# Sixteen attention iterations in a row, another token order and rows of zeros in a two-layer network kernel

**Profile.** The page is one execution under the profiler, slowest core; times in us unless marked ns, Lnnn a source line. Parts: engine busy times, 40 slices in busy tenths (PEclk is TensorE's granted clock), DMA queues, the critical chain, the costliest instruction groups (busy, mean ns, idle before and its releaser), DMA issues. The chain is left out here.

```text
span 1148.9 us, 23280 instructions
## 1 busy us (share of the span) xinstructions
PE 948.7 (83%) x6922; PEld 585.1 (51%) x6923; DVE 831.6 (72%) x2174; ACT 557.9 (49%) x861; POOL 314.0 (27%) x446
## 2 busy tenths in 40 slices
PE   6699999899989999882878787878788875389993
PEld 4333434344434433222657676767666664268882
DVE  5897999799969989693466868666686654366774
ACT  5206776666757777771544243434344331154441
POOL 5402222122222222240332313233141310223323
PEclk9658999999989999995989899989898996699997
DMA  4510111101110110145000000000000000412210
GB/s 160 192 72 4 36 38 37 40 24 36 36 34 26 35 32 3 29 126 202 10 10 1 29 1 29 1 28 17 11 19 1 19 15 5 166 34 66 68 46 28
DMA packets 30681, 50.69 MB, mean 44 GB/s; under 512 B 7448, under 2 KB 20248, under 8 KB 30192
## 3 DMA queue, kind: packets, MB, share of 16 engines
q1 hardware_dynamic: 27760, 42.51, 11.3%
q0 software_dynamic: 2816, 6.84, 1.7%
HBM read 33.84 MB, written 15.23 MB: 43 GB/s over the span
## 5 line engine op out<-in xcount | busy, mean ns | idle before, releaser
L708 ACT ACTIVATE probs<-ps_score 128x1024 f32<-128x1024 f32 (+3 forms) x384 | 290.6, 814 | 173.6 <-PE ps_score L625 172.3
L730 DVE TENSOR_REDUCE row_max<-ps_ring 128x1 f32<-128x512 f32 (+2 forms) x448 | 265.2, 645 | 36.5 <-PE ps_ring L604 24.7
L604 PE MATMUL ps_ring<-k_rows,q_rows 51*128 51x512 bf16 (+3 forms) x768 | 216.8, 355 | 21.1 <-DVE row_max L730 8.3
L583 POOL TENSOR_SCALAR_AFFINE_SELECT probs<-probs 128x256 f32<-128x256 f32 x256 | 105.2, 417 | 355.3 <-ACT probs L708 352.6
L642 PE MATMUL ps_out<-probs,v_quad 128*16 128x512 f32 (+3 forms) x1536 | 165.5, 504 | 1.2 <-POOL probs L583 0.6
L625 PE MATMUL ps_score<-q_rows,k_rows 53*128 53x512 bf16 (+3 forms) x768 | 151.0, 338 | 15.9 <-issue 7.7
L604 PEld LDWEIGHTS ps_ring<-k_rows,q_rows 51*128 51x128 bf16 x768 | 65.5, 95 | 188.1 <-DVE row_max L730 111.6
L1080 PE MATMUL ps_pair<-x_t,upper_parts 128*128 128x512 f32 x288 | 94.2, 423 | 21.6 <-DVE gated L1304 8.0
L730 DVE TENSOR_REDUCE row_max_late<-ps_ring 128x2 f32<-128x256 f32 (+2 forms) x192 | 103.8, 594 | 6.5 <-PE ps_ring L610 4.9
L610 PE MATMUL ps_ring<-mask 64*128 64x64 bf16 x1024 | 98.1, 197 | 0.0
L610 PEld LDWEIGHTS ps_ring<-mask 64*128 64x128 bf16 x1024 | 84.4, 101 | 24.5 <-issue 7.7
(11 more groups left out here) (184 smaller groups left out, 1548.9 us busy)
## 6 DMA issues: line engine op xcount, KB each, us to landing
qk_parts<-probs SPq DMA_DIRECT2D x8, 768.0 KB, 5.7
expert_rows<-slots SPq DMA_DIRECT2D x40, 128.5 KB, 2.1
sb_e<-in_e SPq DMA_DIRECT2D x2, 2048.0 KB, 11.9
q_rows<-qk_parts SPq DMA_DIRECT2D x32, 96.0 KB
k_rows<-qk_parts SPq DMA_DIRECT2D x32, 96.0 KB
q_rows<-qk_parts SPq DMA_DIRECT2D x32, 64.0 KB
k_rows<-qk_parts SPq DMA_DIRECT2D x32, 64.0 KB
x_g<-in_x SPq DMA_DIRECT2D x8, 256.0 KB, 3.1
```

The lines of the kernel that those rows point to most:

```text
L583: pool.affine_select(out=tile, in_=tile, compare_op=ALU.is_ge, fill=0.0, base=0, pattern=[[0, 2], [1, P]], channel_multiplier=-1).then_inc ...
L604: last = pe.matmul(out, q_rows[u][row(a, 0, MAX_ROWS), pair, qb * P:(qb + 1) * P], k_rows[u][row(a, 0, MAX_ROWS), pair, k0:k0 + nk], start ...
L708: act.activation(probs[:, s % (LAG + 1), 2 * pair:2 * pair + 2, span(s):GROUP], ps_score[:, 2 * pair:2 * pair + 2, span(s):GROUP], ACT.Exp ...
L730: dve.tensor_reduce(out, ps_ring[:, place[1], 0:len(heads) * nk].rearrange("p (m k) -> p m k", k=nk), axis=AX.X, op=ALU.max).then_inc(ring ...
```

**Timings so far.**

- measured, median of 3: 1152.88 us (1152.8 to 1152.9)
- profiled execution, its time: 1150.7 us
- its span: 1148.9 us
- mean granted TensorE clock: 0.909
- PE busy: 948.7 us (83%), 6922 matmuls
- DVE busy: 831.6 us (72%)
- ACT busy: 557.9 us (49%)
- POOL busy: 314.0 us (27%)

**Computes.**

```python
x = L0_attn_x                                   # (4, 1024, 128)
# 1. causal attention, 16 heads of 8, ALiBi slopes
q, k, v = split(x @ W_qkv.T)
scores = q @ k.T * 8**-0.5 - slopes * (key - query); masked where key > query
x = layernorm(x + (softmax(scores) @ v) @ W_o.T)
# 2. ternary FFN: silu(x@w1.T*s1) * (x@w2.T*s2), two 512x512 gelu layers, w3
x = layernorm(x + ffn(x))
# 3. gated scan over the 1024 tokens: h[t] = (1-gate)*h[t-1] + gate*tanh(val@Ws.T+b)
x = layernorm(x + (x + h @ W_o.T + b_o))
# 4. shared geglu expert plus the one of 8 geglu experts with the largest logit x@Wg
x = layernorm(x + shared(x) + expert[argmax(x @ Wg)](x))
```

**Change tried.** Three things. The attention loop is replaced by sixteen written-out iterations, so every wait value is a constant. In TOKEN_STEP, turn3 and route move from the end of a step to the start of the next one; scan_mid moves ahead of norm_mix 3, scan_out behind hid2 0, and hid2 1 into norm_scan. The rows of a head are filled with zeros up to 64 (62 for the row maximum): constant loads bring the zeros and ones once for each buffer, and the load of each iteration brings 3 rows of the slope line where it brought 5.

```diff
--- before.py
+++ after.py
@@ -35,9 +35,10 @@
 AHEAD = 4
 LAG = 2
 PART_ROWS = SLOTS * HDIM
-MAX_ROWS = PART_ROWS + 3
-ROWS = MAX_ROWS + 2
+LINE_ROWS = 3
 HALF = 64
+ROWS = HALF
+MAX_ROWS = ROWS - 2
 CHUNKS = SEQ // GROUP
 STEPS = [(c, kb) for c in range(CHUNKS) for kb in range((c + 1) * GROUP_TILES)]
 NSTEPS = len(STEPS)
@@ -163,17 +164,19 @@
     start = 2.0 ** -0.5
     slopes = np.asarray([start * start ** i for i in range(HEADS)], np.float32)
     line = -(slopes[:, None] * np.arange(SEQ, dtype=np.float32)[None, :]).astype(np.float32)
-    rows = np.ones((HEADS, ROWS - PART_ROWS, SEQ), np.float32)
-    for n in range(3):
+    rows = np.ones((HEADS, LINE_ROWS, SEQ), np.float32)
+    for n in range(LINE_ROWS):
         rows[:, n] = (bf16_bits(line).astype(np.uint32) << 16).view(np.float32)
         line = line - rows[:, n]
+    filler = np.ones((ROWS - PART_ROWS, 2, SEQ), np.float32)
+    filler[LINE_ROWS:MAX_ROWS - PART_ROWS] = 0.0
     r = np.arange(P)
     eye = np.eye(P, dtype=np.float32)
     before = (r[None, :] < r[:, None]).astype(np.float32)
 
     return {
         "key_rows": bf16_bits(rows),
-        "one_rows": bf16_bits(np.ones((3, 2, SEQ))),
+        "one_rows": bf16_bits(filler),
         "mask": bf16_bits(half_masks()),
         "eye": eye,
         "earlier": np.ascontiguousarray(before.T),
@@ -269,7 +272,7 @@
         self.part = self.probs[:, :, :, :].rearrange("p s j n -> p (s j n)").bitcast(BF16)[:, 0:2 * 2 * PARTS * SEQ]
         self.part = self.part.rearrange("p (u w s t) -> p u w s t", u=2, w=2, s=PARTS)
         self.parts_out, self.OUTS = [sem("parts_out0"), sem("parts_out1")], 2 * 16
-        self.const_in, self.CONST_IN = [sem("const_in0"), sem("const_in1")], (4 * 16, 2 * (AHEAD - 1) * 16)
+        self.const_in, self.CONST_IN = [sem("const_in0"), sem("const_in1")], (6 * 16, 4 * (AHEAD - 1) * 16)
         self.heads_in, self.HEADS_IN = [sem(f"heads_in{u}") for u in range(AHEAD)], 2 * (2 * len(RUNS) + 1) * 16
 
     def wait_parts(self, eng):
@@ -293,7 +296,9 @@
         for u in buffers:
             for a in range(2):
                 sp.dma_start(self.queries[u][self.of(a, PART_ROWS, MAX_ROWS), :, :],
-                             self.n.ins["one_rows"]).then_inc(self.const_in[min(buffers)], 16)
+                             self.n.ins["one_rows"][0:MAX_ROWS - PART_ROWS]).then_inc(self.const_in[min(buffers)], 16)
+                sp.dma_start(self.keys[u][self.of(a, PART_ROWS + LINE_ROWS, ROWS), :, :],
+                             self.n.ins["one_rows"][LINE_ROWS:ROWS - PART_ROWS]).then_inc(self.const_in[min(buffers)], 16)
 
     def load(self, sp, i, u):
 
@@ -310,7 +315,7 @@
                     sp.dma_start(rows[u][to, :, :], src).then_inc(self.heads_in[u], 16)
                 first += count
             src = self.n.ins["key_rows"].rearrange("(g r a) n t -> g a n r t", g=QUAD, a=2)[bass.ds(g, 1), a]
-            sp.dma_start(self.keys[u][self.of(a, PART_ROWS, ROWS), :, :],
+            sp.dma_start(self.keys[u][self.of(a, PART_ROWS, PART_ROWS + LINE_ROWS), :, :],
                          src.rearrange("g n r t -> (g n) r t")).then_inc(self.heads_in[u], 16)
 
 
@@ -469,10 +474,7 @@
         def iterations(eng, body):
 
             body(0, 0)
-            with eng.Fori(0, ITERS // AHEAD - 1) as k:
-                for u in range(AHEAD):
-                    body(AHEAD * k + 1 + u, (1 + u) % AHEAD)
-            for i in range(ITERS - AHEAD + 1, ITERS):
+            for i in range(1, ITERS):
                 body(i, i % AHEAD)
 
         def known(i, value):
@@ -823,16 +825,16 @@
 
 
 TOKEN_STEP = (
-    ("norm_down", 0, -1), ("gate0", 0, 0), ("gate0", 1, 0), ("split0", 0, 0), ("norm_down", 1, -1), ("split0", 1, 0),
-    ("gate0", 2, 0), ("gate0", 3, 0), ("gate_s", 0, -2), ("norm_down", 2, -1), ("split0", 2, 0), ("split0", 3, 0),
-    ("gate_s", 1, -2), ("norm_down", 3, -1), ("attn", 0, 1), ("norm_down", 4, -1), ("gate_s", 2, -2),
-    ("gate_s", 3, -2), ("hid1", 0, 0), ("rank", 0, -2), ("norm_down", 5, -1), ("norm_down", 6, -1),
+    ("norm_down", 0, -1), ("gate0", 0, 0), ("turn3", 0, -2), ("gate0", 1, 0), ("split0", 0, 0), ("norm_down", 1, -1),
+    ("split0", 1, 0), ("gate0", 2, 0), ("gate0", 3, 0), ("route", 0, -2), ("gate_s", 0, -2), ("norm_down", 2, -1),
+    ("split0", 2, 0), ("split0", 3, 0), ("gate_s", 1, -2), ("norm_down", 3, -1), ("attn", 0, 1), ("norm_down", 4, -1),
+    ("gate_s", 2, -2), ("gate_s", 3, -2), ("hid1", 0, 0), ("rank", 0, -2), ("norm_down", 5, -1), ("norm_down", 6, -1),
     ("scatter", 0, -2), ("down_s", 0, -2), ("turn2", 0, -1), ("mix", 0, 1), ("norm_mix", 0, 1), ("norm_mix", 1, 1),
-    ("norm_mix", 2, 1), ("hid1", 1, 0), ("scan_in", 0, -1), ("norm_mix", 3, 1), ("norm_mix", 4, 1),
-    ("norm_mix", 5, 1), ("hid1", 2, 0), ("scan_mid", 0, -1), ("norm_mix", 6, 1), ("hid1", 3, 0), ("take", 0, 2),
-    ("scan_out", 0, -1), ("hid2", 0, 0), ("norm_scan", 0, -1), ("norm_scan", 1, -1), ("norm_scan", 2, -1),
+    ("norm_mix", 2, 1), ("hid1", 1, 0), ("scan_in", 0, -1), ("hid1", 2, 0), ("scan_mid", 0, -1), ("norm_mix", 3, 1),
+    ("norm_mix", 4, 1), ("norm_mix", 5, 1), ("norm_mix", 6, 1), ("hid1", 3, 0), ("take", 0, 2), ("hid2", 0, 0),
+    ("scan_out", 0, -1), ("norm_scan", 0, -1), ("norm_scan", 1, -1), ("norm_scan", 2, -1), ("hid2", 1, 0),
     ("turn1", 0, 1), ("norm_scan", 3, -1), ("norm_scan", 4, -1), ("norm_scan", 5, -1), ("norm_scan", 6, -1),
-    ("hid2", 1, 0), ("hid2", 2, 0), ("turn3", 0, -1), ("hid2", 3, 0), ("route", 0, -1), ("down", 0, 0),
+    ("hid2", 2, 0), ("hid2", 3, 0), ("down", 0, 0),
 )
 
 BANK_OF = {"attn": "turn", "turn1": "turn", "turn2": "turn", "turn3": "turn",
```

**Effect.** New time over old: 0.9538, so faster.

The changed kernel takes 1099.8 us, median of 4 runs (1096.84 to 1101.34), against 1152.84 us (1152.01 to 1152.9, 4 runs). The ratio is 0.9538, 95% interval 0.9518 to 0.9559: 53 us faster. Its profiled execution took 1096.84 us, with a span of 1094.8 us and a mean granted clock of 0.931.

What follows compares the result with a forecast made beforehand. Attention was taken as bound by TensorE and VectorE together, the token layers by TensorE waiting in its own instruction order; 1152.9 - 10 - 24 - 4 - 1 = 1114 us, predicted as 1115 us, range 1098 to 1134.

Steps and rivals of the forecast that it cites:

- minus 10 us for the attention loop: Attention: matmuls missing round the loop's restarts near 220 and 332 us, 3 and 7 us, almost all come back written out.
- minus 24 us for waits in the token layers: Token layers: 22 us of the state wait and 10 us of the third turning's wait go, 8 us are lost between gates.
- minus 4 us for the clock there: Token layers: less idling should also keep the clock up, booked at 4 us.
- minus 1 us for the rows of zeros: Start of attention: fuller rows may raise the clock earlier, but VectorE bounds that stretch; minus 1 us.
- 22 us for putting hid2's first tile in front of the scan's output product: Token layers: of the 32.5 us wait for the scan's state, 22 us are won, with hid2 in front and scan_mid earlier.
- 10 us for moving the third turning into the next step: Token layers: the third turning's 12.2 us wait for the normalised rows goes; minus 10 us.
- The loss between the gates: Token layers: turning, copying and routing now stand between the gates, where TensorE follows VectorE closely; plus 8 us.
- The wait of hid2 for ScalarE and GpSimd: Token layers: hid2 directly behind the last hid1 will wait about 1 us each for ScalarE and GpSimd.

Runs made afterwards that it cites:

- the kernel with the scan half of the order: Kernel before with only scan_mid ahead of norm_mix 3, scan_out behind hid2 0, hid2 1 inside norm_scan; turn3 and route unmoved: 1161.75 us against 1150.19 us.

**Why the prediction was right, and where a step missed.**

The prediction forecast 1115 us (1098 to 1134), faster; measured were 1099.8 us, inside the range, 1.8 us above its lower end. It summed minus 10 us for the attention loop, minus 24 us for waits in the token layers, minus 4 us for the clock there and minus 1 us for the rows of zeros, 39 us in all, where the two traces show 54 us. The 15 us between are 7 us of clock, 5 to 6 us of waits and 4 us of attention, less the 1 us for the zeros.

**The main cause is the token order.** With the new order of stages alone the kernel took 1109.5 us against 1150.63 us, 41.1 of the 53 us. It puts other work in front of two products in a row that waited for VectorE: the scan's output product, whose wait for the scan's state fell from 32.5 to 3.0 us, and the third turning, whose wait for the normalised rows fell from 12.2 to 6.9 us. In the token layers the same 1839 matmuls took 471.5 us before and 431.3 us after; 29.5 us of the 40.2 are idle time of TensorE that vanished and 10.7 us are matmuls that ran at a higher granted clock. With the whole change but for the rows of zeros the kernel took 1099.91 us, so order and written-out iterations carry all of the gain that is shown; 2 or 3 us for the zeros are not excluded (ratio 0.956, interval 0.9545 to 0.9575, against 0.9538 with them).

**The waits: right that they go, wrong that they are two separate terms.** The prediction booked 22 us for putting hid2's first tile in front of the scan's output product, and 10 us for moving the third turning into the next step, as if each stood alone. Run alone, the first (with the scan's steps moved as in the whole change) made the kernel 11.6 us slower (1161.75 us against 1150.19) and the second 6.0 us faster (1144.24 us). The wait of TensorE for the scan's state fell from 32.5 to 3.0 us in the first, but the next wait in the same order, for the normalised rows, rose from 12.2 to 38.5 us. Only when the turning has left the step does the first move pay: together they gave 41.1 us. Made together they came near what was booked. In the trace after, the first has 29.5 us less wait for the state and 8.2 us more of hid2 for hid1's results, 21.3 us net where 22 were booked. The second has 5.3 us where 10 were booked, as 6.9 of the 12.2 us are one wait in the last step and stay; what it is worth is that the wait did not become 38.5 us.

**The loss between the gates: wrong, it did not come there.** The prediction added 8 us because turning and routing now stand between the gates, where TensorE follows VectorE closely. In the trace after, the wait of TensorE's matmuls for the gated product is 0.9 us, against 8.0 before; that turning and routing fill just this wait is the likely reading. A loss of 5.7 us came in a place that the prediction did not name: the product behind hid2 now follows hid2 directly and waits for ScalarE. Both together are minus 1.4 us where plus 8 were booked. The wait of hid2 for ScalarE and GpSimd was foreseen: 5.7 and 3.4 us over 8 groups, somewhat under the 1 us each that was said.

**The clock in the token layers: mis-sized, 4 us booked, 10.7 us measured.** Before, the granted clock of the window 640 to 680 us was 0.91 and of the whole stage 0.89; after, it is 1.00 from 586 to 866 us and 0.93 over the stage. Shorter waits gave back twice here: the wait itself, and the matmuls that ran at 1.2 GHz behind it. The 64 matmuls behind the wait for the state took 421 ns in the median before and 275 ns after.

**The loop: right that the restarts cost it, and its size lies between 8 and 14 us.** The prediction took 10 us from the matmuls missing round the two restarts. With the iterations written out alone the kernel took 1141.83 us against 1150.19, minus 8.4 us, and on top of the new token order they gave 9.6 us (1109.5 to 1099.91); in the trace with the iterations written out alone attention ended 13.9 us earlier. At the restarts TensorE stood still for 4.1 and 3.6 us with nothing that the profile shows to wait for, and the other engines waited for it (in 222 to 224 us TensorE was busy 0.31 us, VectorE, ScalarE and GpSimd 0.00). Then the clock was 0.50, for 8 us behind the second one. The written-out iterations showed no stop. The Trainium skill, "Runtime: NRT & Kernel Launch", section "Instruction fetch mechanics", says that a taken branch to a target outside the instruction window must first fetch it, while straight code is fetched ahead. The traces agree: the stops are at the two jumps back, with instruction packets on the DMA queues within 1.5 us of the beginning of each, and nowhere in the written-out iterations. The token layers' own loop jumps back once too, at 726 us, and TensorE was busy 1.83 of the 2 us behind it; its body has some 460 matmuls and that of attention some 1100. That the code's length makes this difference was not tested.

**The rows of zeros: the 1 us booked for an earlier rise of the clock has nothing to do with them.** In the trace after, the clock is 1.00 from 92 us on, where it was 0.56 in 92 to 98 us before; but it is the same with the iterations written out and no zeros, and with nothing changed but the place of the third turning and of the routing in the token order. Alone, the zeros gave 3.4 us (1146.8 against 1150.19 us), in the whole change none that can be shown. Why they gave anything alone is open; no run measured the clock behind each restart over many executions. Their added constant loads are hidden as said, though there are eight of them and not six.

**What to carry to other kernels.**

When an engine waits twice in a row in its own issue order, the first wait can hide the second: here, filling the first with other work took 29.5 us from it and added 26.3 us to the second, until its consumer was moved too. So follow a moved stage to all that waits on its result before booking the wait as won, and try such moves together, since either alone may be worth little or make it slower (11.6 us slower and 6.0 us faster alone, 41.1 us faster together). Before booking a wait at its full sum, look how much of it falls in the last step, where there is nothing left to fill it.

A loop with four iterations of this size in its body cost TensorE 3.5 to 4.1 us at each jump back, with the other engines waiting for it, and the low clock behind it; a loop in the same kernel with less than half as many matmuls in its body cost nothing at its jump. Where straight code is affordable, compare the matmul counts of windows with and without a restart to see what it is worth.

**What the runs showed of the hardware.**

At the start of attention TensorE was busy 5.2 to 6.0 of 6 us in each window from 50 to 86 us of the kernel after, and the granted clock stayed at 0.50 (1.2 GHz) all that time. It rose to 1.00 only after the first float32 products with the values (from 88.7 us) had started beside the bf16 products, and so it did with 53 rows (from 88.5 us, with the iterations written out alone). That these products are the reason was not tested. Two windows of the kernel after:

```profile
50.00:56.00 6.00, 6.00 (x28) 2.20 (x26) 5.97 (x12) 0.00 (x0) 0.00 (x0) 0.50 0.34 88
56.00:62.00 6.00, 5.88 (x26) 2.19 (x26) 6.00 (x12) 0.00 (x0) 0.00 (x0) 0.50 0.24 82
```

The Trainium skill, "TensorE: Matmul & The Clock Gate", section "Part 1: The HAM clock gate (the "warmup" mystery)", says that the clock stands at 1.2 GHz by default and that a busy array is let up to 2.4 GHz. Here it stayed at 1.2 GHz through 36 us in which TensorE was busy 33.4 us; page and measurement differ, and the measurement decides. What this cost was not measured; VectorE was busy 5.2 to 6.0 of 6 us beside it in the same windows.

The length of attention differed by 3.0 us between four kernels whose attention code, with the loop, is the same, each profiled once: its last product started at 512.6 to 515.6 us. The clock behind the second restart differed too: 0.50 over 334 to 342 us in the kernel before, 0.86 in the kernel with the scan half of the order. A difference of a few microseconds there can't be read from one trace.
